# Moving three additions and a product of the MLP's residual to GpSimd, and VectorE's and TensorE's work on the next block forward

## The chip, the cores and the metric

One core of one Trainium2 chip runs the whole program. The metric is the device time of one execution, in microseconds (us). Before the change three runs took 3288.03, 3288.51 and 3295.23 us; their median is 3288.51 us. The engines are TensorE (PE in the profile, its weight loads apart as PEld), VectorE (DVE), ScalarE (ACT), GpSimd (POOL) and SyncE (SP), whose queue issues the transfers.

## The reference, cut to what matters

The input x is 8 sequences of 1024 rows of 256 values. The program computes an adaptive-layernorm layer: a Mamba-2 mixer, then the mixer's own two-layer MLP, then a gated feed-forward. The change is in the MLP. `mod` holds six vectors of 256 values per sequence.

```python
    out = y + residual                                   # y: the mixer's result; out is stored as o1
    h = layernorm(out, ln_w, ln_b)
    h = jax.nn.relu(h @ mlp_w1 + mlp_b1) @ mlp_w2 + mlp_b2     # 256 -> 1024 -> 256
    return h + out
...
    ga = (2 * (ga >= 0) - 1) * jnp.maximum(jnp.abs(ga), 0.25)  # one gate per sequence and column
    x = x + ga * _L0_attn_ref(...)                       # stored as x1, which the feed-forward reads
```

So for each row, x1 = x + ga * (relu(LN(o1) @ w1 + b1) @ w2 + b2 + o1). All values are float32; every matrix product is made of three products of rounded halves (high by high, high by low, low by high).

## The kernel before

Three stages run one after the other: the mixer, the MLP (function `mlp`) and the feed-forward. A few tables are made ahead of them. The MLP takes the 8192 rows in 16 blocks n = 0 to 15 of 512 rows. A block's rows of o1 lie in `ob[n % 2]` (mo in the profile) and those of x in `xb[n % 2]` (mx), both 128 partitions by 4 groups by 256 columns.

For one block the work goes as follows.

- SyncE loads o1, x and, for every second block, the gate (mgate). The load of block n + 2 is queued behind the store of x1 of block n, and waits until that store has landed (L1273). So the rows of block n + 1 are fetched when block n - 1 has ended.
- VectorE's `variances(n + 1)` takes the mean and variance of each row (L1398 to L1406), GpSimd's `power` raises them to -1/2 (L1388), and VectorE's `normalise(n + 1)` writes the normalised rows nrm (L1411).
- TensorE's `transposes(n + 1, k)` turns nrm, for column half k = 0 and 1, into the one PSUM bank `front` (L1310). ScalarE's `affine` reads it twice, for the value and its rounded high half; VectorE's `front_low` makes the low half al (L1417).
- First layer: for each of 8 tiles m of 128 hidden columns, TensorE makes 6 products of 512 columns in a PSUM bank mtile (three banks in turn). ScalarE writes the rounded relu hh (L1367) and the exact relu hf (L1371; three buffers, so hf of tile m waits until VectorE has used that of tile m - 3). VectorE writes the low half hl (L1430).
- Second layer: four accumulators macc, one for each group of 128 rows, 24 products of 256 columns each. An early part covers hidden tiles 0 to 5 for all four groups (18 products a group), a late part tiles 6 and 7 (6 a group).
- End of the block: VectorE adds b2 to ob (L1446), then each accumulator (L1454), multiplies by the gate (L1459) and adds the result to xb (L1463), which releases the store.

VectorE, TensorE, ScalarE and GpSimd each run their instructions in the order in which the code lists them; no scheduler reorders them. An instruction that waits holds back all behind it on its engine. In VectorE's loop over m, before the change, the b2 addition stands behind tile 1, `variances(n + 1)` behind tile 4 and `normalise(n + 1)` behind tile 7. In blocks 3 to 13 there is other work in the loop: 44 pieces of the feed-forward's weights are tested for being exact after rounding, one behind each of tiles 2 to 5 of a block. ScalarE rounds a piece (L1378) once VectorE has compared the previous one, and VectorE compares it (L1436); these blocks are called piece blocks below.

Of the kernel before, what the change touches and what calls it, by code (L numbers as in the profile page):

```python
# [5 lines left out]
ALU = mybir.AluOpType  # L6
# [7 lines left out]
P = 128  # L14
B, L, D = 8, 1024, 256
HALF = 512
NU = L // HALF
NC = HALF // P
KD = D // P
# [1178 lines left out]
def mlp(nc, ctx, sem, g):  # L1198
# [61 lines left out]
    with ExitStack() as own:  # L1260
# [44 lines left out]
        def _(pe):  # L1305
# [14 lines left out]
            for n in blocks:  # L1320
                for m in range(KF):
                    key = (n, m)
                    pe.wait_ge(tiles.free(key), tiles.used_before(0, key))
                    for k in range(KD):
                        if m == 0:
                            if n == 0 and k == 0:
                                pe.wait_ge(s_m1, 32)
                            pe.wait_ge(c_al.sem, c_al.at(0, KD * n + k + 1))
                        mm = product(tile[tiles.slot(key)][:], [w[:, k, m * P:(m + 1) * P] for w in wm1],
                                     [a[:, k, :] for a in (ah, al)], k == 0, k == KD - 1)  # L1330
                    mm.then_inc(tiles.full(key), 1)
                for ks in (range(EARLY), range(EARLY, KF)):
                    for c in range(NC):
                        if n == 0 and ks[0] == 0 and c == 0:
# [7 lines left out]
                                         [w[:, k, :] for w in wm2], k == 0, k == KF - 1)  # L1342
                        if ks[-1] == KF - 1:
                            mm.then_inc(sums[c].full(n), 1)
                        if ks[0] == 0 and c < KD and n + 1 < MLP_BLOCKS:
                            transposes(n + 1, c)
            pe.wait_ge(s_count, len(PIECES) + 1)
            key = blocks[-1]
            pe.wait_ge(fronts.free((key, 1)), fronts.used(0, (key, 1)))
# [34 lines left out]
        @block.gpsimd  # L1384
        def _(pool):
            def power(n):
                pool.wait_ge(c_stat.sem, c_stat.at(0, n + 1))
                pool.tensor_tensor(rstd[:], var[:], neg_half[:, 0:NC], ALU.pow).then_inc(c_rstd.sem, 1)  # L1388

            for n in blocks:  # L1390
                power(n)

        @block.vector
        def _(dve):
# [29 lines left out]
            for n in blocks:  # L1424
                s, b = n % 2, n // NU
                for m in range(KF):
# [10 lines left out]
                                                 in1=rounded[:].bitcast(F32), op0=ALU.add,  # L1437
                                                 op1=ALU.not_equal, accum_out=count[:, p:p + 1]).then_inc(s_count, 1)
                    if n + 1 < MLP_BLOCKS:
                        if m == 4:  # L1440
                            variances(n + 1)
                        if m == 7:
                            normalise(n + 1)
                    if m == 1:
                        dve.wait_ge(c_norm.sem, c_norm.at(0, n + 1))
                        dve.tensor_tensor(ob[s][:], ob[s][:], b2r[:].unsqueeze(1).to_broadcast([P, NC, D]), ALU.add)\  # L1446
                            .then_inc(c_base.sem, 1)
                if n + 1 < MLP_BLOCKS:
                    front_low(n + 1, 0)
                    front_low(n + 1, 1)  # L1450
                dve.wait_ge(c_base.sem, c_base.at(0, 2 * n + 1))
                for c in range(NC):
                    dve.wait_ge(sums[c].full(n), sums[c].filled(0, n))
                    dve.tensor_tensor(ob[s][:, c, :], acc[c][:, 0:D], ob[s][:, c, :], ALU.add)\  # L1454
                        .then_inc(sums[c].free(n), 1)
                for c in range(NC):
                    dve.wait_ge(sums[c].free(n), sums[c].used(0, n))
                dve.wait_ge(h_gate.full(b), h_gate.filled(0, b))
                dve.tensor_tensor(ob[s][:], ob[s][:], gate[b % 2][:].unsqueeze(1).to_broadcast([P, NC, D]), ALU.mult)\  # L1459
                    .then_inc(c_base.sem, 1)  # L1460
                dve.wait_ge(c_base.sem, c_base.at(0, 2 * n + 2))
                dve.wait_ge(h_x.full(n), h_x.filled(0, n))
                dve.tensor_tensor(xb[s][:], xb[s][:], ob[s][:], ALU.add).then_inc(c_x1.sem, 1)  # L1463
            dve.wait_ge(s_count, len(PIECES))
            dve.tensor_reduce(total[:], count[:], AX.X, ALU.add).then_inc(s_count, 1)
# [316 lines left out]
```

## Time and profile before

| | before |
|---|---|
| median of three runs | 3288.51 us |
| the profiled execution, and its span | 3288.03 us, 3286.2 us |
| busy over the span: PE, DVE, ACT, POOL | 2893.6, 2002.8, 1257.5, 782.2 us |
| mean granted TensorE clock of the span | 0.94 |
| the mixer stage | to about 1441 us |
| the MLP stage | about 1441 to 1898 us |
| the feed-forward | from about 1900 us to the end |

The span is the stretch from the first to the last instruction of the profiled execution. A matmul's time in a row is its own latency; matmuls overlap, so the pace is read from starts or from a window. A wait row names the engine that waited, the tile and line of the waiting instruction, and who released it. A granted clock of 1.00 is the full 2.4 GHz, and 0.5 is 1.2 GHz. In a timeline row the bracket gives the idle time just before, if there was any, and what ended it.

### The profile page before, as it was taken

What the parts mean: (1) busy time and instruction counts of PE and PEld (TensorE: products, weight loads), DVE (VectorE), ACT (ScalarE), POOL (GpSimd) and SP (SyncE); (2) the same over time, 40 slices, a digit from 0 to 9 for tenths busy, and PEclk for the clock granted to TensorE, in tenths of its full rate; (3) what the DMA queues carried; (4) which work ended last, traced back from release to release, by engine and by line L of the source; (5) the groups of instructions that cost most, each with busy time, mean ns of one, the idle gap of its engine ahead of it and who ended that gap; (6) DMA issues with size and microseconds to landing.
All of it is one profiled execution on the core that took longest, in us unless ns stands there. A gap on an engine that the chain in (4) does not pass through costs nothing. (4 is left out here: it accounts for less than half of the span.)

```text
span 3286.2 us, 46643 instructions
## 1 busy us (share of the span) xinstructions
PE 2893.6 (88%) x17254; PEld 2215.8 (67%) x17254; DVE 2002.8 (61%) x3954; ACT 1257.5 (38%) x1978; POOL 782.2 (24%) x748
## 2 busy tenths in 40 slices
PE   0588888888888888969988979999999999999999
PEld 0355555555555555558877868787878787878787
DVE  5799989999999999855666533333333333333333
ACT  0455555555555555534555422222222222222221
POOL 5033233333333333320000022222222222222222
PEclk6799989999998999989989989999999999999999
DMA  3000101010101010034211100000000000000000
GB/s 121 28 27 19 34 19 34 20 34 20 34 19 34 19 34 10 28 106 176 73 62 60 47 21 14 16 13 16 13 16 13 15 14 15 13 16 13 15 10 11
DMA packets 104860, 107.11 MB, mean 33 GB/s; under 512 B 35896, under 2 KB 98616, under 8 KB 102976
## 3 DMA queue, kind: packets, MB, share of 16 engines
q1 hardware_dynamic: 99520, 103.81, 9.7%
q8 instruction: 159, 2.61, 0.3%
q10 hardware_dynamic: 5120, 0.19, 0.1%
q14 instruction: 61, 0.50, 0.0%
HBM read 71.41 MB, written 40.94 MB: 34 GB/s over the span
## 5 line engine op out<-in xcount | busy, mean ns | idle before, releaser
L1575 PE MATMUL fbank<-hid,fw 128*128 128x512 f32 x4096 | 962.3, 395 | 0.0
L1575 PEld LDWEIGHTS fbank<-hid,fw 128*128 128x128 f32 x4096 | 765.7, 187 | 187.4
L1725 DVE TENSOR_TENSOR hid<-fhf,hid 128x512 fp32r<-128x512 f32 x384 | 265.4, 691 | 704.4 <-POOL hid L1682 704.4
L803 ACT ACTIVATE mh<-ebank 128x512 f32<-128x512 f32 x512 | 302.8, 601 | 587.9 <-PE ebank L658 587.1
L1682 POOL TENSOR_SCALAR hid<-fhf 128x512 fp32r<-128x512 f32 x384 | 270.6, 705 | 1044.3 <-ACT fhf L1654 760.7
L672 PE MATMUL yin<-mh,xpad 128*32 128x128 f32 x4096 | 345.6, 291 | 104.0 <-DVE mh L1094 102.9
L1094 DVE SCALAR_TENSOR_TENSOR mh<-mh,gm 128x512 f32<-128x512 f32 x512 | 397.0, 782 | 3.1 <-ACT mh L803 3.0
L672 PEld LDWEIGHTS yin<-mh,xpad 128*32 128x32 f32 x4096 | 198.1, 113 | 269.1 <-DVE mh L1094 146.4
L645 PE MATMUL ebank<-ah,win 128*128 128x512 f32 x640 | 246.5, 425 | 6.7 <-DVE al L988 3.6
L1042 DVE SCALAR_TENSOR_TENSOR xc<-cin,cw,xc 128x512 f32<-128x512 f32 x288 | 240.9, 837 | 0.3
L1654 ACT ACTIVATE fhf<-fbank,sh2c 128x512 f32<-128x512 f32 x128 | 88.0, 687 | 382.5 <-PE fbank L1575 382.5
L1598 PE MATMUL fbank<-fah,fw 128*128 128x512 f32 x512 | 205.1, 401 | 16.3 <-issue 12.5
L658 PE MATMUL ebank<-cright,cleft 102*128 102x512 bf16 x512 | 208.2, 407 | 8.6 <-ACT ecs L858 4.3
L1654 ACT ACTIVATE fhf<-fbank,sh1c 128x512 f32<-128x512 f32 x128 | 88.0, 688 | 320.8 <-PE fbank L1575 320.7
L1315 PE MATMUL macc<-wm,mhh 128*128 128x256 f32 x1024 | 202.0, 298 | 3.7 <-DVE mhl L1430 2.7
L1598 PE MATMUL fbank<-fal,fw 128*128 128x512 f32 x512 | 203.6, 398 | 0.0
L1645 ACT ACTIVATE sa<-fbank,s1c 128x512 f32<-128x512 f32 x128 | 88.2, 690 | 264.1 <-PE fbank L1598 241.8
L1315 PEld LDWEIGHTS macc<-wm,mhh 128*128 128x128 f32 x1024 | 170.3, 203 | 7.7 <-DVE mhl L1430 6.2
L899 POOL TENSOR_TENSOR rms<-ms,neg_half 128x1 f32<-128x1 f32 x64 | 88.3, 1380 | 336.7 <-DVE ms L1119 336.7
L1315 PE MATMUL mtile<-mah,wm 128*128 128x512 f32 x512 | 165.3, 398 | 1.0 <-DVE mal L1417 1.0
L907 POOL TENSOR_TENSOR yg<-yin_s,yoff_s 128x512 f32<-128x512 f32 x56 | 90.8, 1621 | 314.3 <-DVE yoff_s L1112 314.3
L645 PEld LDWEIGHTS ebank<-ah,win 128*128 128x128 f32 x640 | 122.6, 192 | 41.5 <-DVE al L988 9.7
(183 smaller groups left out, 4644.3 us busy)
## 6 DMA issues: line engine op xcount, KB each, us to landing
fx<-x_d SPq DMA_DIRECT2D x17, 512.0 KB, 3.9
xs<-in_x SPq DMA_DIRECT2D x16, 512.0 KB, 4.4
h_d<-in_h SPq DMA_DIRECT2D x16, 512.0 KB, 5.2
o_d<-o SPq DMA_DIRECT2D x16, 512.0 KB, 3.1
mo<-o_d SPq DMA_DIRECT2D x16, 512.0 KB, 3.8
mx<-in_x SPq DMA_DIRECT2D x16, 512.0 KB, 4.8
x_d<-mx SPq DMA_DIRECT2D x16, 512.0 KB, 2.8
fw<-h_d SPq DMA_DIRECT2D x2, 4096.0 KB, 14.9
```

Source lines behind the costliest of these rows:

```text
L645: mm = pe.matmul(o, left[a], right[c], start=(first and n == 0), stop=(last and n == 2))
L658: pe.matmul(fresh(key)[:], cleft[q // NC % 2][:, q % NC, :], cright[q % 2][:, G4 * i:G4 * (i + 1), :].rearrange("k h t -> k (h t)"), start ...
L672: mm = pe.matmul(yin[q % 2][row:row + 2 * HD, h // HQ, :], xpad[q % 2][:, h // 2, h % 2, :, :].rearrange("s w d -> s (w d)"), mh[h_mh.slot ...
L803: nc.scalar.activation(mh[h_mh.slot((q, i))][:].rearrange("s h t -> s (h t)"), tile(key)[:], ACT.Exp).then_inc(free(key), 1)
L1042: ins = dve.scalar_tensor_tensor(out=xc[j % 2][:, m, :], in0=cin[:, m, t:t + HALF], scalar=cw[:, m, t:t + 1], in1=xc[j % 2][:, m, :], op0= ...
L1094: dve.scalar_tensor_tensor(out=m_[:], in0=m_[:], scalar=1.0, in1=gm[q % 2][:].unsqueeze(1).to_broadcast([P, G4, P]), op0=ALU.min, op1=ALU. ...
L1315: mm = pe.matmul(o, left[i], right[j], start=(first and t == 0), stop=(last and t == 2))
L1575: mm = pe.matmul(bank[banks.slot(key)][:], w[:, k, m * P:(m + 1) * P].bitcast(dt), h[:, k, :].bitcast(dt), start=(k + n == 0), stop=(k == ...
L1598: mm = pe.matmul(bank[banks.slot(key)][:], w[:, k, m * P:(m + 1) * P].bitcast(dt), h[:, k, :].bitcast(dt), start=(k + n == 0), stop=(k == ...
L1654: nc.scalar.activation(hf[j % 3][:], bank[banks.slot(key)][:], ACT.Gelu, scale=s[:, m:m + 1]).then_inc(banks.free(key), 1)
L1682: pool.tensor_scalar(hid[i % 2][0][:, m, :], hf[j % 3][:], 1.0, 0.0, ALU.mult, ALU.add)\
L1725: dve.tensor_tensor(hid[i % 2][1][:, m, :], hf[j % 3][:], hid[i % 2][0][:, m, :].bitcast(F32), ALU.subtract).then_inc(c_lo.sem, 1)
```

## The change

Four things change in `mlp`, none elsewhere.

1. On VectorE, `variances(n + 1)` stands behind tile 1 instead of tile 4, and `normalise(n + 1)` behind tile 5 instead of tile 7.
2. On TensorE, the transposes of column half 0 stand between the two layers instead of behind the first group's early part; those of half 1 stay behind the second group's early part.
3. The residual is regrouped as x1 = (x + gate * (o1 + b2)) + gate * acc. The bracket is computed on GpSimd in three instructions over 128 x 1024 elements, queued behind `power(n + 1)`.
4. VectorE multiplies each accumulator by the gate into xb (four instructions of 128 x 256, one input in PSUM) and adds ob to xb (one of 128 x 1024). Before, it had the four, and three of 128 x 1024.

```diff
--- before.py
+++ after.py
@@ -1329,6 +1329,8 @@
                         mm = product(tile[tiles.slot(key)][:], [w[:, k, m * P:(m + 1) * P] for w in wm1],
                                      [a[:, k, :] for a in (ah, al)], k == 0, k == KD - 1)
                     mm.then_inc(tiles.full(key), 1)
+                if n + 1 < MLP_BLOCKS:
+                    transposes(n + 1, 0)
                 for ks in (range(EARLY), range(EARLY, KF)):
                     for c in range(NC):
                         if n == 0 and ks[0] == 0 and c == 0:
@@ -1342,8 +1344,8 @@
                                          [w[:, k, :] for w in wm2], k == 0, k == KF - 1)
                         if ks[-1] == KF - 1:
                             mm.then_inc(sums[c].full(n), 1)
-                        if ks[0] == 0 and c < KD and n + 1 < MLP_BLOCKS:
-                            transposes(n + 1, c)
+                        if ks[0] == 0 and c == 1 and n + 1 < MLP_BLOCKS:
+                            transposes(n + 1, 1)
             pe.wait_ge(s_count, len(PIECES) + 1)
             key = blocks[-1]
             pe.wait_ge(fronts.free((key, 1)), fronts.used(0, (key, 1)))
@@ -1387,8 +1389,22 @@
                 pool.wait_ge(c_stat.sem, c_stat.at(0, n + 1))
                 pool.tensor_tensor(rstd[:], var[:], neg_half[:, 0:NC], ALU.pow).then_inc(c_rstd.sem, 1)
 
+            power(0)
             for n in blocks:
-                power(n)
+                s, b = n % 2, n // NU
+                g_ = gate[b % 2][:].unsqueeze(1).to_broadcast([P, NC, D])
+                if n + 1 < MLP_BLOCKS:
+                    power(n + 1)
+                pool.wait_ge(h_o.full(n), h_o.filled(0, n))
+                pool.wait_ge(c_norm.sem, c_norm.at(0, n + 1))
+                pool.tensor_tensor(ob[s][:], ob[s][:], b2r[:].unsqueeze(1).to_broadcast([P, NC, D]), ALU.add)\
+                    .then_inc(c_base.sem, 1)
+                pool.wait_ge(c_base.sem, c_base.at(0, 3 * n + 1))
+                pool.wait_ge(h_gate.full(b), h_gate.filled(0, b))
+                pool.tensor_tensor(ob[s][:], ob[s][:], g_, ALU.mult).then_inc(c_base.sem, 1)
+                pool.wait_ge(c_base.sem, c_base.at(0, 3 * n + 2))
+                pool.wait_ge(h_x.full(n), h_x.filled(0, n))
+                pool.tensor_tensor(ob[s][:], ob[s][:], xb[s][:], ALU.add).then_inc(c_base.sem, 1)
 
         @block.vector
         def _(dve):
@@ -1437,29 +1453,20 @@
                                                  in1=rounded[:].bitcast(F32), op0=ALU.add,
                                                  op1=ALU.not_equal, accum_out=count[:, p:p + 1]).then_inc(s_count, 1)
                     if n + 1 < MLP_BLOCKS:
-                        if m == 4:
+                        if m == 1:
                             variances(n + 1)
-                        if m == 7:
+                        if m == 5:
                             normalise(n + 1)
-                    if m == 1:
-                        dve.wait_ge(c_norm.sem, c_norm.at(0, n + 1))
-                        dve.tensor_tensor(ob[s][:], ob[s][:], b2r[:].unsqueeze(1).to_broadcast([P, NC, D]), ALU.add)\
-                            .then_inc(c_base.sem, 1)
                 if n + 1 < MLP_BLOCKS:
                     front_low(n + 1, 0)
                     front_low(n + 1, 1)
-                dve.wait_ge(c_base.sem, c_base.at(0, 2 * n + 1))
+                dve.wait_ge(h_gate.full(b), h_gate.filled(0, b))
+                dve.wait_ge(c_base.sem, c_base.at(0, 3 * n + 3))
                 for c in range(NC):
                     dve.wait_ge(sums[c].full(n), sums[c].filled(0, n))
-                    dve.tensor_tensor(ob[s][:, c, :], acc[c][:, 0:D], ob[s][:, c, :], ALU.add)\
+                    dve.tensor_tensor(xb[s][:, c, :], acc[c][:, 0:D], gate[b % 2][:], ALU.mult)\
                         .then_inc(sums[c].free(n), 1)
-                for c in range(NC):
-                    dve.wait_ge(sums[c].free(n), sums[c].used(0, n))
-                dve.wait_ge(h_gate.full(b), h_gate.filled(0, b))
-                dve.tensor_tensor(ob[s][:], ob[s][:], gate[b % 2][:].unsqueeze(1).to_broadcast([P, NC, D]), ALU.mult)\
-                    .then_inc(c_base.sem, 1)
-                dve.wait_ge(c_base.sem, c_base.at(0, 2 * n + 2))
-                dve.wait_ge(h_x.full(n), h_x.filled(0, n))
+                dve.wait_ge(sums[NC - 1].free(n), sums[NC - 1].used(0, n))
                 dve.tensor_tensor(xb[s][:], xb[s][:], ob[s][:], ALU.add).then_inc(c_x1.sem, 1)
             dve.wait_ge(s_count, len(PIECES))
             dve.tensor_reduce(total[:], count[:], AX.X, ALU.add).then_inc(s_count, 1)
```

VectorE from the end of block 0 through block 1, before (mo_0 and mo_1 are the two buffers of o1, mhl the low halves, mstats, mmv and mvar the statistics of the next block, mnrm its normalised rows):

```order
L1454 TENSOR_TENSOR mo_0<-macc,mo_0 128x256 x4
L1459 TENSOR_TENSOR mo_0<-mo_0,mgate 128x1024
L1463 TENSOR_TENSOR mx<-mx,mo_0 128x1024
L1430 TENSOR_TENSOR mhl<-mhf,mhh 128x512 x2
L1446 TENSOR_TENSOR mo_1<-mo_1,b2r 128x1024
L1430 TENSOR_TENSOR mhl<-mhf,mhh 128x512 x3
L1398 BN_STATS mstats<-mo_0 128x6 x4
L1403 BN_AGGR mmv<-mstats 128x2 x4
L1406 TENSOR_SCALAR mvar<-mmv 128x4
L1430 TENSOR_TENSOR mhl<-mhf,mhh 128x512 x3
L1411 TENSOR_SCALAR mnrm<-mo_0,mmv,mrstd 128x256 x4
```

The same place of VectorE's order with the change:

```order
L1467 TENSOR_TENSOR mx<-macc,mgate 128x256 x4
L1470 TENSOR_TENSOR mx<-mx,mo_0 128x1024
L1446 TENSOR_TENSOR mhl<-mhf,mhh 128x512 x2
L1414 BN_STATS mstats<-mo_0 128x6 x4
L1419 BN_AGGR mmv<-mstats 128x2 x4
L1422 TENSOR_SCALAR mvar<-mmv 128x4
L1446 TENSOR_TENSOR mhl<-mhf,mhh 128x512 x4
L1427 TENSOR_SCALAR mnrm<-mo_0,mmv,mrstd 128x256 x4
```

The first statistics instruction, which waits for the load of the next block's o1, has moved ahead of three of the low halves, the normalising ahead of two, and three large instructions have become one.

TensorE at the end of the first layer of a block, before and then with the change (mtile is the first layer, mfront the transposes, macc the second layer):

```order
L1315 MATMUL mtile<-mah,wm 128x512 x2
L1315 MATMUL mtile<-mal,wm 128x512
L1315 MATMUL mtile<-mah,wm 128x512
L1315 MATMUL macc<-wm,mhh 128x256 x2
L1315 MATMUL macc<-wm,mhl 128x256
```

```order
L1315 MATMUL mtile<-mah,wm 128x512 x2
L1315 MATMUL mtile<-mal,wm 128x512
L1315 MATMUL mtile<-mah,wm 128x512
L1310 MATMUL mfront<-ident,mnrm 128x128 x4
L1315 MATMUL macc<-wm,mhh 128x256 x2
```

The 18 products of group 0's early part now stand behind the transposes instead of ahead of them.

GpSimd at the start of the MLP, with the change (before, the stage has nothing but sixteen L1388, mrstd, which is L1390 here):

```order
L1390 TENSOR_TENSOR mrstd<-mvar,neg_half 128x4 x2
L1400 TENSOR_TENSOR mo_0<-mo_0,b2r 128x1024
L1404 TENSOR_TENSOR mo_0<-mo_0,mgate 128x1024
L1407 TENSOR_TENSOR mo_0<-mo_0,mx 128x1024
L1390 TENSOR_TENSOR mrstd<-mvar,neg_half 128x4
```

Three large two-input instructions now follow each block's power.

## Rows read from the trace of the kernel before

**Rows 1.** Windows, MLP stage: busy PE, PEld, DVE, ACT, POOL; clock, DMA share, GB/s.
```profile
1455.00:1895.00 440.00, 400.02 (x2421) 358.83 (x2421) 262.02 (x553) 223.74 (x360) 20.86 (x15) 0.94 0.24 85
```

**Rows 2.** Waits of the stage: who waited for what, us, times, longest.
```profile
PE mfront L1310 <- DVE mnrm L1411: 49.7, 16, 15.6
...
DVE mstats L1398 <- DMA mo<-o_d: 4.4, 5, 1.0
```

**Rows 3.** Timeline, SyncE's queue: start, us, engine, line, transfer.
```profile
1484.73 0.40 SPq L1296 DMA_DIRECT2D x_d<-mx  x1
...
1620.03 0.38 SPq L1296 DMA_DIRECT2D x_d<-mx  x1
1622.81 0.37 SPq L1274 DMA_DIRECT2D mo<-o_d  x1
...
1647.98 0.38 SPq L1296 DMA_DIRECT2D x_d<-mx  x1
...
1874.27 22.89 SPq L1296 DMA_DIRECT2D x_d<-mx  x2
```

**Rows 4.** Timeline of TensorE at its transposes; bracket: idle before, releaser.
```profile
1633.03 1.12 PE L1310 MATMUL mfront<-ident,mnrm 128*128 128x128 f32 x4 [2.50 <-DVE mnrm L1411]
```

**Rows 5.** Windows after the transposes of three blocks, and of products alone.
```profile
1606.50:1609.20 2.70, 2.67 (x23) 2.67 (x24) 0.49 (x1) 1.45 (x2) 0.00 (x0) 1.00 0.00 0
1633.00:1637.10 4.10, 4.07 (x22) 4.07 (x23) 0.69 (x1) 1.45 (x2) 0.00 (x0) 0.60 0.00 0
1662.00:1667.00 5.00, 4.94 (x24) 4.95 (x24) 0.69 (x2) 1.45 (x2) 0.00 (x0) 0.50 0.00 0
1609.80:1616.80 7.00, 7.00 (x61) 7.00 (x60) 1.97 (x4) 1.43 (x2) 0.00 (x0) 1.00 0.01 2
```

**Rows 6.** Timeline of VectorE in that block.
```profile
1616.86 0.42 DVE L1454 TENSOR_TENSOR mo<-macc,mo 128x256 f32<-128x256 f32 x1 [0.28 <-PE macc L1315]
1617.51 1.23 DVE L1459 TENSOR_TENSOR mo<-mo,mgate 128x1024 f32<-128x1024 f32 x1 [0.23 <-DVE mo L1454]
1618.77 1.23 DVE L1463 TENSOR_TENSOR mx<-mx,mo 128x1024 f32<-128x1024 f32 x1
...
1620.96 0.69 DVE L1430 TENSOR_TENSOR mhl<-mhf,mhh 128x512 fp32r<-128x512 f32 x1 [0.36 <-ACT mhf L1371]
...
1627.13 1.40 DVE L1398 BATCH_NORM_STATS2 mstats<-mo 128x6 f32<-128x256 f32 x4
...
1629.17 0.69 DVE L1430 TENSOR_TENSOR mhl<-mhf,mhh 128x512 fp32r<-128x512 f32 x1
...
1631.60 1.37 DVE L1411 TENSOR_SCALAR mnrm<-mo,mmv,mrstd 128x256 f32<-128x256 f32 x4
```

**Rows 7.** DMA issues of the stage: KB each, median us to landing.
```profile
mo<-o_d SPq DMA_DIRECT2D x14, 512.0 KB, 3.8
```

**Rows 8.** Timeline of ScalarE in that block.
```profile
1625.77 0.63 ACT L1378 ACTIVATE rounded<-fw 128x512 fp32r<-128x512 f32 x1
```

**Rows 9.** Single lines: x count: ns min/median/max, first and last start.
```profile
L918 POOL TENSOR_TENSOR yl<-yg,yh x64: 1262/1285/2079, 170.9 to 1428.3; 128x512 fp32r<-128x512 f32 x64
...
L1682 POOL TENSOR_SCALAR hid<-fhf x384: 620/624/1176, 1920.9 to 3272.6; 128x512 fp32r<-128x512 f32 x192
...
L1667 POOL TENSOR_SCALAR fah<-faf x17: 1047/1048/1058, 1913.6 to 3243.2; 128x1024 fp32r<-128x1024 f32 x17
...
L1388 POOL TENSOR_TENSOR mrstd<-mvar,neg_half x16: 1017/1388/1412, 1447.1 to 1857.7; 128x4 f32<-128x4 f32 x16
...
L961 DVE TENSOR_SCALAR nrm<-res,mv,rstd x64: 400/409/1433, 97.4 to 1289.0; 128x256 f32<-128x256 f32 x64
```

**Rows 10.** Timeline of GpSimd, an earlier stage.
```profile
624.01 1.59 POOL L907 TENSOR_TENSOR yg<-yin_s,yoff_s 128x512 f32<-128x512 f32 x1 [0.88 <-DVE yoff_s L1112]
625.68 1.27 POOL L914 TENSOR_TENSOR yg<-yg,sz 128x512 f32<-128x512 f32 x1
```

**Rows 11.** Timeline of VectorE, the same moment.
```profile
624.39 3.35 DVE L961 TENSOR_SCALAR nrm<-res,mv,rstd 128x256 f32<-128x256 f32 x4
```

## The prediction, made before the changed kernel was run

> **What bounds the kernel now.** The change lies in the MLP stage, so the first view is its window: of 440 us TensorE is busy 400 and VectorE 262, GpSimd 21, at a granted clock of 0.94 [rows 1]. TensorE sets the pace, and what it lacks must be looked for in the waits. There is one large one: the transposes wait for the normalised rows of the next block, 16 times for 49.7 us in all [rows 2]; but for the first, longest wait that is some 2.3 us a block. The queue of SyncE gives the blocks: from the store of block 0 to that of block 14 it takes 1874.27 - 1484.73 = 389.5 us, 27.8 a block [rows 3]. The idle time also costs clock. In a block in which TensorE stayed at 1.00 after the transposes, 23 instructions took 2.70 us; after an idle time of 2.50 us [rows 4] as many took 4.1 at 0.60, and in another block 24 took 5.0 at 0.50 [rows 5]. At 0.50 the clock is 1.2 GHz. So a block has at most 2.5 + 1.4 = 3.9 us to give.
>
> Inside a block I count from Z, the moment when TensorE has ended the block before: Z = 1616.82 in the rows, just ahead of the last VectorE read of an accumulator [rows 6]. Before the change: low half 1 ends at Z + 4.8; the statistics start at Z + 10.3 and take 2.04 until the next low half; the normalised rows are there at 1631.60 + 1.37, Z + 16.15, and the transposes start at Z + 16.2 [rows 4, 6]. The store of the block before goes out at Z + 3.2 (1620.03), the load of o1 behind it at Z + 6.0 (1622.81) [rows 3], and this lands 3.8 us later [rows 7], Z + 9.8. That is only half a us before the statistics, and in 5 blocks they waited for it already, up to 1.0 us [rows 2]. This is the row on which the forecast turns: tile 4 is as early as the data allow.
>
> **What the change costs, part by part.**
>
> *The end of a block.* VectorE's last accumulator read ends at Z + 0.46; the two large instructions behind it, of 1.23 each with 0.23 ahead [rows 6], become one. The last addition ends at Z + 1.92 instead of Z + 3.18, 1.26 us sooner. TensorE does not wait for it, but the store does, and so does the load: o1 of the next block lands at Z + 8.5 instead of Z + 9.8.
>
> *The statistics behind tile 1.* VectorE reaches them at Z + 4.8 and waits to Z + 8.6. Behind them in its queue stand low halves 2 to 7, the compares and `normalise`. They last 2.04, to Z + 10.6. In a piece block four low halves and four compares follow, 4 x 0.61 + 4 x 0.69 = 5.2 us (the pace is 0.08 below the 0.69 of a row, and a compare has a second small read), and 1.37 for `normalise`. A compare waits for ScalarE's rounding of 0.63 [rows 8], and this for the compare before it; where these alternate, and where hf4 and hf5 stand behind the roundings, I count 0.9. Sum: 10.6 + 5.2 + 1.4 + 0.9 = Z + 18.1, two us later than before, although `normalise` has been moved up by two tiles. In a block without pieces it is 10.6 + 4 x 0.61 + 1.4 = Z + 14.5. TensorE meanwhile ends its first layer; tile 7 needs the bank of tile 4 and so hf4, at about Z + 13.8, but the transposes are later still, so that this costs nothing.
>
> *GpSimd's three instructions.* Behind `power` (1.39 us [rows 9]), so from about Z + 12.1, GpSimd runs three of 128 x 1024 with two inputs. None of that shape is in the trace. One input, 512 to 1024 columns, goes from 0.62 to 1.05, so 0.20 is fixed; two inputs take 1.26 at 512 [rows 9]; 2 x 1.06 + 0.20 = 2.33 us. The ends are 1.26 + 0.43 = 1.7, if a second half costs what it costs with one input, and twice the 1.59 of [rows 10], 3.2, if the waiting in that row doubles too. I take 2.33. GpSimd is otherwise idle and its result is wanted only at the end of the block, near Z + 30, so by busy time these are free.
>
> They are not free for VectorE. In the mixer, beside two such instructions of GpSimd [rows 10], four `tensor_scalar` of VectorE took 3.35 us [rows 11]; the same four take 1.37 when GpSimd rests [rows 6]. The line shows it too: median 409 ns, longest 1433 [rows 9]. So each GpSimd instruction, 1.27 of work, held VectorE for 0.99, that is for its length less 0.28. Here that makes 2.33 - 0.28 = 2.05 each, 6.15 for three. What is held are the low halves, the compares (two inputs in SBUF each) and `normalise`, all ahead of the transposes; GpSimd's chain runs from Z + 12.1 to about Z + 20. In a piece block some 0.25 of it falls into VectorE's own waits for ScalarE: 5.9. The ends are nothing and 3 x 3.2 = 9.6.
>
> The Trainium skill has a rule against this change (SBUF — State Buffer, Who interferes with whom): a GpSimd instruction that reads SBUF and a VectorE one with two SBUF inputs, or in a two-port mode, exclude each other for the whole instruction, and whoever starts first goes first. The rows above bear out the exclusion. By its full length, 2.33 instead of 2.05, the sum would be 3 x 0.28 x 15 = 13 us higher, some 3440.
>
> *The transposes, then all of the second layer.* In a piece block they start at 18.1 + 5.9 + 0.06 = Z + 24.05, without pieces at 14.5 + 6.15 + 0.06 = Z + 20.7. Before, TensorE needed from there 1644.77 - 1633.03 = 11.74 to the next Z (1647.98 less the 3.21 by which a store follows its Z [rows 3]), of it 1.4 of low clock, so 10.3. Now the 18 products that used to fill the wait stand behind it: 61 instructions take 7.00 [rows 5], 0.117 each, 2.1 us. That makes 12.4. For the clock I take 1.6 of the 1.4 to 2.3 that the rows show; the idle time, some 12 us, is longer than any of those. Nothing as the lower end. A piece block: 24.05 + 12.4 + 1.6 = 38.05. Another: 34.7.
>
> *Sum.* Blocks 1 to 14 hold 11 piece blocks and 3 others: 418.6 + 104.1 = 522.7, less 389.5, is +133. Block 0 is taken like another without pieces, 34.7 for 27.8: +7. Block 15 prepares nothing, and its end comes 1.3 sooner. +139. The profiled execution took 3288.0 (its span is 3286.2), half a us below the median: 3288 + 139 = 3427 us.
>
> **The rivals.**
>
> *A: faster.* The load does not hold the statistics, TensorE finds the rows ready at the end of the first layer, and 3.9 us a block go, for 15 blocks: -58, less 1 at the end, 3229. For it stands that the wait for `normalise` is real [rows 2]. Against it stands the landing. To break even the transposes must start at 16.2 - 2.1 = Z + 14.1, and with the chain above, unheld, the statistics at Z + 4.6; o1 comes at Z + 8.5. I give it 3%.
>
> *B: slower, but VectorE is not held.* If GpSimd is shut out instead until VectorE has normalised, or its chain falls elsewhere, piece blocks take 18.15 + 12.4 + 1.6 = 32.15 and others 28.55: 353.7 + 85.7 - 389.5 = +50; with block 0, +1, and the end -1, 3338. The long rows are only the few that met GpSimd; for a chain of low halves without a pause no row says who wins each time. 14%.
>
> *C: held longer.* GpSimd needs 3.2 and the clock costs 2.3: 3 x 0.87 + 0.7 = 3.3 a block more, 50 in all, 3477. The broadcast operands may be slower, but nothing in the rows says so. 8%.
>
> **How the numbers follow.** The forecast has 75%. Its own range is 3385 (GpSimd at 1.7 us: 3 x 0.63 x 15 = 28 less, and some of the clock) to 3460. The range goes down to B and up to C: 3335 to 3478, which leaves A, and half of what lies at both ends. A change of 0.2%, 6.6 us, is about what a measurement tells from none. Faster is A, 3%; 1% for no change, where A comes half true; slower 96%.
>
> **What the changed profile would show.** Right: VectorE's statistics wait for o1 in nearly every block, near 3.7 us each; the transposes' wait for mnrm is some 9 to 13 us a block, no longer 2.5; GpSimd's new lines take near 2.3 us, and low halves, compares or mnrm beside them 2 us more than 0.69; stores 38 us apart in piece blocks; the stage's clock well below 0.94. The VectorE wait alone with GpSimd's lines beside quick low halves would be B. Wrong altogether: stores less than 27 us apart, with no wait of VectorE for o1. If low halves are held yet the blocks keep below 33 us, TensorE was not waiting for them, and the step from VectorE to the transposes is what failed.

## The result, and the profile after

The changed kernel takes 3418.36 us, the median of four runs (3411.39 to 3423.02), against 3288.53 for the kernel before. The ratio is 1.039, with an interval of 1.0371 to 1.0408. The forecast was 3427; 139 us more had been forecast and 130 came. The profiled execution has a span of 3417.2 us against 3286.2.

The queue of SyncE, before [rows 3], gives the blocks of the MLP; columns are start, us, engine, line and transfer:

```profile
1489.12 0.40 SPq L1296 DMA_DIRECT2D x_d<-mx  x1
...
1745.32 0.38 SPq L1296 DMA_DIRECT2D x_d<-mx  x1
1748.11 0.37 SPq L1274 DMA_DIRECT2D mo<-o_d  x1
...
1782.88 0.38 SPq L1296 DMA_DIRECT2D x_d<-mx  x1
...
2005.12 22.89 SPq L1296 DMA_DIRECT2D x_d<-mx  x2
```

From the store of block 0 to that of block 14 it is now 516.0 us, not 389.5; the piece block shown takes 37.56 us. That is 126.5 of the 131 us of span. The rest is block 0, which takes 35.9 us instead of 28.4, less 1.5 at the end of the stage, less 1.6 because the stage began sooner in this execution.

What VectorE does in the block that starts at Z = 1743.57 (compare [rows 6]):

```profile
1751.90 1.41 DVE L1414 BATCH_NORM_STATS2 mstats<-mo 128x6 f32<-128x256 f32 x4 [3.50 <-DMA mo<-o_d]
...
1756.01 2.60 DVE L1452 SCALAR_TENSOR_TENSOR differs<-fw,rounded 128x512 f32<-128x512 f32 x1 [0.15 <-ACT rounded L1380]
...
1758.54 2.85 DVE L1446 TENSOR_TENSOR mhl<-mhf,mhh 128x512 fp32r<-128x512 f32 x1
1761.31 2.82 DVE L1452 SCALAR_TENSOR_TENSOR differs<-fw,rounded 128x512 f32<-128x512 f32 x1
...
1764.07 0.68 DVE L1446 TENSOR_TENSOR mhl<-mhf,mhh 128x512 fp32r<-128x512 f32 x1
...
1765.52 1.38 DVE L1427 TENSOR_SCALAR mnrm<-mo,mmv,mrstd 128x256 f32<-128x256 f32 x4
```

GpSimd in the same block:

```profile
1754.12 1.39 POOL L1390 TENSOR_TENSOR mrstd<-mvar,neg_half 128x4 f32<-128x4 f32 x1 [28.10 <-DVE mvar L1422]
1755.48 2.58 POOL L1400 TENSOR_TENSOR mo<-mo,b2r 128x1024 f32<-128x1024 f32 x1
1758.14 2.70 POOL L1404 TENSOR_TENSOR mo<-mo,mgate 128x1024 f32<-128x1024 f32 x1
1760.92 2.67 POOL L1407 TENSOR_TENSOR mo<-mo,mx 128x1024 f32<-128x1024 f32 x1
```

The two are to be read side by side. The statistics wait 3.50 us for the load. Then each GpSimd instruction has exactly one of VectorE's at its side that takes 2.60 to 2.85 us instead of 0.69, and ends some 0.55 us after it. As soon as the chain is over, at 1763.59, low halves and compares are at 0.68 again. Normalise ends at 1766.90, Z + 23.3; before it was Z + 16.15.

TensorE's start of the transposes (before [rows 4]), and the waits of blocks 1 to 14:

```profile
1766.95 0.90 PE L1310 MATMUL mfront<-ident,mnrm 128*128 128x128 f32 x3 [6.84 <-DVE mnrm L1427]
```

```profile
PE mfront L1310 <- DVE mnrm L1427: 103.6, 14, 9.6
...
DVE mstats L1414 <- DMA mo<-o_d: 50.4, 14, 3.8
...
PE mtile L1315 <- ACT mhf L1373: 42.8, 11, 4.1
```

TensorE waits 103.6 us for normalise in these 14 blocks and 42.8 for ScalarE's reading of tile 4, where [rows 2] had 49.7 for the first of these in the whole stage. In the block shown it first waits 3.81 us for tile 4's bank, goes on at 1757.18 (Z + 13.6), and then waits 6.84 for normalise: 10.7 us of idle time in all. The statistics wait in 14 blocks of 14, not in 5. Two windows, blocks 1 to 14 and the stretch behind one block's transposes; columns are the stretch, its length, busy (and count) of PE, PEld, DVE, ACT and POOL, granted clock, DMA share and GB/s:

```profile
1488.00:2004.00 516.00, 369.64 (x2130) 324.60 (x2129) 292.92 (x481) 202.51 (x324) 137.66 (x59) 0.86 0.19 65
1767.00:1773.60 6.60, 6.60 (x42) 6.60 (x43) 1.79 (x3) 1.63 (x3) 0.00 (x0) 0.71 0.00 0
```

The clock of the stage is 0.86 instead of 0.94 [rows 1], and behind the transposes it is part of the time at 1.2 GHz, as in [rows 5]. From the transposes to the next Z it takes 37.56 - 23.38 = 14.18 us.

### The profile page after: what moved, and what is told of

It is laid out like the page before. It is cut to its first block and busy times, and to the rows that moved or that the text cites. A ratio compares the mean times of both kernels' runs of the same rounds, so it can differ in the third digit from the quotient of the medians.

```text
span 3417.2 us, 46659 instructions
## 1 busy us (share of the span) xinstructions
PE 2913.7 (85%) x17254; PEld 2225.1 (65%) x17254; DVE 2058.8 (60%) x3922; ACT 1260.0 (37%) x1978; POOL 909.8 (27%) x796
## 5 line engine op out<-in xcount | busy, mean ns | idle before, releaser
L1315 PE MATMUL mtile<-mah,wm 128*128 128x512 f32 x512 | 179.6, 424 | 43.7 <-ACT mhf L1373 42.8
L1315 PEld LDWEIGHTS mtile<-mah,wm 128*128 128x128 f32 x512 | 103.3, 202 | 73.9 <-ACT mhf L1373 47.6
```

The costliest lines, as they stand in the source:

```text
L1315: mm = pe.matmul(o, left[i], right[j], start=(first and t == 0), stop=(last and t == 2))
```

## The experiments

The runs on the chip after the first ones came out some 8 to 10 us longer for the kernel before too (medians 3296.3 to 3299.0), so each variant is given as its ratio to the kernel before on the same chip, and in us as that ratio times 3288.5. "Stage" is the time from TensorE's first product of block 0 to its last of block 14, from the traces: 418.0 us before, 551.9 with the change.

The expectations weigh three theories, by letters of their own. H is the theory of the prediction: wait for the load, holds, second layer behind the transposes. N says that the holds cost nothing and the early wait for the load made the loss. C, which is not the C of the prediction, says that the new place of the transposes made most of it. Z is counted as in the prediction.

| variant | ratio and interval | us | stage |
|---|---|---|---|
| the change | 1.039 [1.0371, 1.0408] | 3417 | 551.9 |
| the change again, beside its last two variants | 1.0395 [1.0378, 1.0412] | 3418 | 552.1 |
| change, statistics and normalise back | 1.0399 [1.0381, 1.0416] | 3420 | 550.4 |
| change, GpSimd's chain after normalise | 1.0103 [1.0074, 1.0132] | 3322 | 456.3 |
| change, three buffers for o1 | 1.024 [1.0221, 1.0259] | 3367 | 503.5 |
| before, transposes moved | 1.0115 [1.0098, 1.0132] | 3326 | 458.6 |
| before, residual on GpSimd | 1.0278 [1.0255, 1.0301] | 3380 | 514.8 |
| before, statistics and normalise moved | 1.015 [1.0128, 1.0171] | 3338 | 465.2 |
| change without GpSimd's first instruction | 1.0316 [1.0297, 1.0334] | 3392 | 528.4 |
| change, GpSimd's instructions in quarters | 1.0269 [1.0252, 1.0287] | 3377 | 513.7 |
| buffers, early statistics, all on VectorE | 0.9835 [0.9817, 0.9853] | 3234 | 363.5 |
| the same with the residual on GpSimd | 0.9827 [0.9807, 0.9846] | 3232 | 364.1 |

### GpSimd's chain after normalise

```diff
-                pool.wait_ge(c_norm.sem, c_norm.at(0, n + 1))
+                pool.wait_ge(c_norm.sem, c_norm.at(0, min(n + 2, MLP_BLOCKS)))
```

> The changed kernel, but GpSimd's three instructions of block n wait until VectorE has normalised block n + 1. Their number and size are the same. H: no hold ahead of normalise, which ends at Z + 18.1 in a block with pieces and Z + 14.5 in the others, instead of 23.3 and 20.5; the holds then fall on low halves 6 and 7, which TensorE needs only some 9 us later. 5.2 x 11 + 6.0 x 4 = 81 less: 3337 us. N: 3418 us, as nothing else is changed. C: 3418 us.

Measured: 1.0103, 3322 us, 96 us less than the change; 81 had been expected. The same three instructions of the same size are there, only no longer ahead of normalise, and N and C both said that nothing would be won; both fall. VectorE, then GpSimd, then TensorE in the block with Z = 1602.86:

```profile
1616.42 0.69 DVE L1446 TENSOR_TENSOR mhl<-mhf,mhh 128x512 fp32r<-128x512 f32 x1 [0.45 <-ACT mhf L1373]
...
1619.32 1.38 DVE L1427 TENSOR_SCALAR mnrm<-mo,mmv,mrstd 128x256 f32<-128x256 f32 x4
...
1622.93 1.78 DVE L1433 TENSOR_TENSOR mal<-maf,mah 128x512 fp32r<-128x512 f32 x1 [1.03 <-ACT mah L1360]
```

```profile
1620.84 3.32 POOL L1400 TENSOR_TENSOR mo<-mo,b2r 128x1024 f32<-128x1024 f32 x1 [6.07 <-DVE mnrm L1427]
```

```profile
1620.76 0.66 PE L1310 MATMUL mfront<-ident,mnrm 128*128 128x128 f32 x4 [1.38 <-DVE mnrm L1427]
```

Normalise ends at Z + 17.8 here, 17.9 in most piece blocks, instead of 23.3: with the load still waited for, the holds in a piece block are worth 5.4 us on the way to TensorE. That is less than the 6.2 by which the three rows of the change are longer, since VectorE, when it is not held, waits for ScalarE itself: 0.97 us between the statistics and normalise here, 0.30 in the block of the change. In block 1, without pieces, it ends at Z + 14.2, where the change has 20.5. The hold has not vanished: it now falls on a low half al (1.78 us for 0.69), which TensorE needs only for the next block. And GpSimd's first instruction takes 3.32, since it waits for the two low halves that VectorE has ready. The 15 us beyond the expectation are partly clock: TensorE idles only 1.38 us ahead of the transposes shown, and from them to the end of that block it takes 30.31 - 17.90 = 12.4 us, the full clock, where the change needs 14.2. Other piece blocks need more, 13.3 us on average against 14.1 in the change; they run from 30.3 to 33.0 us.

### Three buffers for o1

```diff
-    ob = [sb(f"mo1_{j}", [P, NC, D]) for j in range(2)]
+    ob = [sb(f"mo1_{j}", [P, NC, D]) for j in range(3)]
...
                 sp.wait_ge(c_x1.sem, c_x1.at(0, n + 1))
                 sp.dma_start(x1_d[n // NU, rows_of(n), :].rearrange("(c p) d -> p c d", p=P), xb[n % 2][:])\
                     .then_inc(h_x.free(n), 16)
+                if n + 3 < MLP_BLOCKS:
+                    load_o(n + 3)
```

> The changed kernel with three buffers for o1 instead of two, and each load of o1 issued one block sooner, so that the statistics behind tile 1 find their rows. H: VectorE's waits for o1 (50.4 us in 14) go; the statistics start at Z + 4.9 instead of 8.3. Normalise ends at Z + 19.7 in a block with pieces and Z + 17.4 in the others, since the three holds stay: 3.6 x 11 + 3.1 x 3 = 49 less, 3369 us. N: without the wait the early places pay in full, TensorE finds the rows ready at the end of its first layer, and the kernel is at 3240 us or below. C: 3418 us.

Measured: 1.024, 3367 us, against 3369 expected. VectorE in the block with Z = 1623.71:

```profile
1628.45 1.40 DVE L1421 BATCH_NORM_STATS2 mstats<-mo 128x6 f32<-128x256 f32 x4
...
1635.12 2.82 DVE L1453 TENSOR_TENSOR mhl<-mhf,mhh 128x512 fp32r<-128x512 f32 x1
...
1642.07 1.38 DVE L1434 TENSOR_SCALAR mnrm<-mo,mmv,mrstd 128x256 f32<-128x256 f32 x4
```

The statistics start at Z + 4.7 without a wait, and normalise ends at Z + 19.7, as worked out. The load accounts for 48 us of stage, and no more: the holds stay. N falls for the second time.

### The transposes alone

```diff
+                if n + 1 < MLP_BLOCKS:
+                    transposes(n + 1, 0)
                 for ks in (range(EARLY), range(EARLY, KF)):
...
-                        if ks[0] == 0 and c < KD and n + 1 < MLP_BLOCKS:
-                            transposes(n + 1, c)
+                        if ks[0] == 0 and c == 1 and n + 1 < MLP_BLOCKS:
+                            transposes(n + 1, 1)
```

> The kernel before with only the new place of the transposes of half 0, ahead of the second layer. H: normalise still ends at Z + 16.15, and 18 products of 0.117 us now stand behind it instead of in the wait: 2.1 us a block, with some more low clock in the blocks without pieces: 15 x 2.1 + 3 = 34 more, 3322 us. N: the same within 10 us. C: most of the loss of 130 us, 3400 us or more.

Measured: 1.0115, 3326 us, where H had 3322 and C 3400 or more. Two stores:

```profile
1613.41 0.38 SPq L1296 DMA_DIRECT2D x_d<-mx  x1
1644.16 0.38 SPq L1296 DMA_DIRECT2D x_d<-mx  x1
```

A piece block takes 30.75 us, where normalise still ends at Z + 16.15. C falls.

### The residual on GpSimd alone

The diff is the one of the change for GpSimd and for the end of VectorE's block; the other places stay.

> The kernel before with only the regrouped residual: three instructions on GpSimd, the accumulators multiplied into mx, one large addition left on VectorE. Statistics, normalise and transposes stand where they stood. H: VectorE has 2 large instructions fewer (2.4 us a block), yet the three holds lie ahead of normalise, at about Z + 22.4 in a block with pieces and Z + 20.5 in the others instead of 16.15 and 15.1; the 18 products still fill part of the wait. 6.2 x 11 + 5.4 x 4 = 90 more: 3378 us. N: VectorE's saved work shortens the way to normalise or changes nothing: 3260 to 3290 us.

Measured: 1.0278, 3380 us, against 3378 expected by H and at most 3290 by N. VectorE in the block with Z = 1630.22:

```profile
1643.59 3.43 DVE L1444 TENSOR_TENSOR mhl<-mhf,mhh 128x512 fp32r<-128x512 f32 x2
1646.94 5.48 DVE L1425 TENSOR_SCALAR mnrm<-mo,mmv,mrstd 128x256 f32<-128x256 f32 x4
```

Normalise ends at Z + 22.2 (expected 22.4), where before the change it was Z + 16.15. VectorE has less to do than before the change, and the kernel is 91 us slower. That is the clearest case of the hold, since nothing stands ahead of normalise in VectorE's queue that did not before, and two large instructions fewer do: one at the end of the block before, and the addition of b2.

### Statistics and normalise alone

```diff
-                        if m == 4:
+                        if m == 1:
                             variances(n + 1)
-                        if m == 7:
+                        if m == 5:
                             normalise(n + 1)
```

> The kernel before with only the new places in VectorE's queue: statistics behind tile 1 (ahead of the b2 addition), normalise behind tile 5. H: VectorE waits for o1 to Z + 9.9, then the statistics, the b2 addition, four low halves and four compares stand ahead of normalise: Z + 20.6 in a block with pieces, Z + 17.0 in the others. 4.3 x 11 + 2.9 x 3 = 56 more, 3345 us. N (early places pay): 3230 to 3290 us.

Measured: 1.015, 3338 us, against 3345. An earlier place in the queue made normalise later; VectorE in the block with Z = 1604.36, where it ends at Z + 20.4 (expected 20.6):

```profile
1623.40 1.38 DVE L1411 TENSOR_SCALAR mnrm<-mo,mmv,mrstd 128x256 f32<-128x256 f32 x4
```

TensorE's and VectorE's waits from 1490 to 1820 us:

```profile
PE mtile L1315 <- ACT mhf L1371: 58.6, 9, 7.5
DVE mstats L1398 <- DMA mo<-o_d: 55.6, 11, 5.8
```

TensorE's wait has moved as well: it stands now in the first layer, for the bank of tile 4, because the rounding of a block's second piece waits for a compare that stands behind the statistics, and hf4 stands behind that rounding on ScalarE. So in the piece blocks H had the wrong path: it let normalise set the start of the transposes at Z + 20.6. They start at Z + 21.1 to 23.5 without a wait for normalise, and 10.2 us later the block is over, at the full clock, where before the change most piece blocks needed 11.6 to 12.8. Two errors of opposite sign cancel there, and that 3338 came so near to 3345 is in part luck.

### Statistics and normalise back, the rest of the change kept

```diff
-                        if m == 1:
+                        if m == 4:
                             variances(n + 1)
-                        if m == 5:
+                        if m == 7:
                             normalise(n + 1)
```

> The changed kernel, but with the statistics behind tile 4 and normalise behind tile 7 again; transposes and GpSimd's three instructions stay as changed. Counting from Z (end of the block before): H, the theory of the prediction (the statistics wait for the load, GpSimd's instructions hold VectorE's in front of normalise, TensorE starts the second layer only then): no wait for o1, statistics at Z + 10.3, GpSimd's chain from Z + 13.8, and three holds of some 2.07 us still ahead of normalise: it ends at about Z + 22.4 instead of Z + 23.3 in a block with pieces, and unchanged, Z + 20.5, in the others. 3418 - 11 x 0.9 = 3408 us. N, the rival that the holds cost nothing and the early wait for the load made the loss: normalise ends near Z + 16.2, 7 us less in each of 11 blocks, 3340 us. C, the rival that the new place of the transposes (18 products behind them, low clock) made most of it: nothing is won, 3418 us, with normalise done long before the transposes.

Measured: 1.0399, 3420 us; in time this is what C said, and not the 3408 of H. The trace, VectorE and then TensorE in the block with Z = 1681.92:

```profile
1692.03 1.40 DVE L1414 BATCH_NORM_STATS2 mstats<-mo 128x6 f32<-128x256 f32 x4
...
1695.28 3.43 DVE L1446 TENSOR_TENSOR mhl<-mhf,mhh 128x512 fp32r<-128x512 f32 x2
1698.64 5.49 DVE L1427 TENSOR_SCALAR mnrm<-mo,mmv,mrstd 128x256 f32<-128x256 f32 x4
```

```profile
1704.18 1.12 PE L1310 MATMUL mfront<-ident,mnrm 128*128 128x128 f32 x4 [11.06 <-DVE mnrm L1427]
```

The path is as H has it: no wait for the load, three holds (one in the two low halves, two in the four of normalise, 5.49 instead of 1.38), normalise at Z + 22.2 where 22.4 was expected. It is followed at once by the transposes, so that C, which wanted normalise done long before, falls. What H got wrong is how little of this reaches the time. The piece blocks take 36.9 us on average instead of 37.5, as 14.6 us follow the transposes and not 14.1; TensorE now idles for 11 us in one stretch. Block 0 takes 40.3 instead of 35.9. The two traces show where this comes from: the rows of block 1 are loaded at the start of the stage, so in block 0 the statistics wait for no load in either place. First the change (block 0 starts at 1451.50), then this run (at 1460.56):

```profile
1460.27 1.40 DVE L1414 BATCH_NORM_STATS2 mstats<-mo 128x6 f32<-128x256 f32 x4
```

```profile
1473.83 1.40 DVE L1414 BATCH_NORM_STATS2 mstats<-mo 128x6 f32<-128x256 f32 x4
```

The early place gives them 4.5 us there, normalise ends at Z + 21.5 instead of 25.1, and 14.3 instead of 15.2 us follow. H had left block 0 out. The sum is no gain.

### One GpSimd instruction fewer

```diff
-                pool.tensor_tensor(ob[s][:], ob[s][:], b2r[:].unsqueeze(1).to_broadcast([P, NC, D]), ALU.add)\
-                    .then_inc(c_base.sem, 1)
```

> The changed kernel without the first of GpSimd's three instructions: the addition of b2 to the residual is left out. H: each GpSimd instruction holds VectorE once ahead of normalise, for 2.05 to 2.2 us, so normalise ends 2.1 us sooner in each of 15 blocks, at Z + 21.2 with pieces and Z + 18.4 without: 32 less than the changed kernel. N: nothing changes. A third theory, that the hold is one wait whatever the number of instructions, also says that nothing changes.

This kernel leaves out b2, so its output is not the layer's. Measured: 1.0316, 3392 us, 26 less than the change on the same chip (1.0395), where 32 were expected. VectorE in the block with Z = 1632.38:

```profile
1644.79 2.60 DVE L1449 SCALAR_TENSOR_TENSOR differs<-fw,rounded 128x512 f32<-128x512 f32 x1 [0.15 <-ACT rounded L1380]
...
1647.33 2.85 DVE L1443 TENSOR_TENSOR mhl<-mhf,mhh 128x512 fp32r<-128x512 f32 x1
1650.10 0.68 DVE L1449 SCALAR_TENSOR_TENSOR differs<-fw,rounded 128x512 f32<-128x512 f32 x1
```

Two instructions are long, and the third is back at 0.68. Normalise ends at Z + 21.2 in the piece blocks and Z + 18.4 in the first of the others, as written, 2.1 us sooner. So the hold goes by instruction. Some of it is given back as low clock: the stretch behind the transposes is between 13.7 and 15.2 us, where the change has 13.7 to 14.3.

### The GpSimd instructions in quarters

```diff
-                pool.tensor_tensor(ob[s][:], ob[s][:], g_, ALU.mult).then_inc(c_base.sem, 1)
+                for c in range(NC):
+                    last = pool.tensor_tensor(ob[s][:, c, :], ob[s][:, c, :], gate[b % 2][:], ALU.mult)
+                last.then_inc(c_base.sem, 1)
```

(and the same for the two additions).

> The changed kernel with each of GpSimd's three instructions of 128 x 1024 split into four of 128 x 256. H with a hold by instruction: VectorE gets in between them, so no single hold is longer than some 0.8 us, but there are twelve. Each costs its length less about 0.28, 0.73 - 0.28 = 0.45 by the estimate from the rows, 5.4 us in all instead of 6.2: 15 x 0.8 = 12 less than the changed kernel. If GpSimd's fixed time is larger than the 0.2 taken so far, it comes out even or slower. If VectorE, once let in, kept GpSimd out until its own queue is empty, normalise would end near Z + 18 and 80 would go.

Measured: 1.0269, 3377 us, 41 less than the change; I had expected 12. VectorE and GpSimd in the block with Z = 1691.95:

```profile
1706.40 1.21 DVE L1457 SCALAR_TENSOR_TENSOR differs<-fw,rounded 128x512 f32<-128x512 f32 x1
...
1709.82 3.06 DVE L1432 TENSOR_SCALAR mnrm<-mo,mmv,mrstd 128x256 f32<-128x256 f32 x4
```

```profile
1703.85 4.36 POOL L1401 TENSOR_TENSOR mo<-mo,b2r 128x256 f32<-128x256 f32 x4
1708.28 3.65 POOL L1406 TENSOR_TENSOR mo<-mo,mgate 128x256 f32<-128x256 f32 x4
1712.00 3.73 POOL L1411 TENSOR_TENSOR mo<-mo,mx 128x256 f32<-128x256 f32 x4
```

A single hold is 0.52 us in such a compare (1.21 for 0.69), near the 0.45 expected. What I missed is the number: the two engines now take turns, each GpSimd instruction waits for one of VectorE's, the chain lasts until 1715.7 instead of ending well ahead of normalise, and when normalise ends at 1712.88 (Z + 20.9) the last addition has hardly begun. Nine of VectorE's instructions were held ahead of it, the four of normalise among them, for 3.8 us in all instead of 6.2. In the blocks without pieces normalise ends at Z + 16.5, four us sooner than with whole instructions.

### Two versions meant to beat both

Both have the three buffers, and in VectorE's queue

```diff
-                        if m == 4:
+                        if m == 1:
                             variances(n + 1)
-                        if m == 7:
+                        if m == 3:
                             normalise(n + 1)
```

with the transposes in their old place. The first keeps the residual on VectorE, with its b2 addition behind tile 7. The second has the change's residual on GpSimd, held back until low half 7 is made:

```diff
+                pool.wait_ge(c_hl.sem, c_hl.at(0, KF * (n + 1)))
```

> A version meant to beat both: the kernel before, all on VectorE, with three buffers for o1 and its load one block sooner, the statistics behind tile 1, normalise behind tile 3, and the b2 addition behind tile 7. H: statistics at Z + 4.9, normalise ends at about Z + 11, ahead of the end of group 0's early part (Z + 13.3), so TensorE neither idles nor loses its clock: a block takes 23.6 us instead of 27.8. 15 x 4.1 = 62 less, 3227 us. N and C say the same of the load, but C expects the low clock to stay for another reason: 3260 us.

> As the version that is meant to beat both (three buffers for o1, statistics behind tile 1, normalise behind tile 3, transposes in their old place), but with the change's regrouped residual on GpSimd, whose three instructions start when VectorE has made low half 7. H: the holds fall on the two low halves al of the next block and on nothing TensorE waits for; the chain ends near Z + 24, just when the first accumulator is read. The same as without GpSimd within 5 us, 3227 us, and not faster, as VectorE is not what bounds the block. If the holds still reach TensorE, 1 to 2 us a block more, 3250 us.

Measured: 0.9835 and 0.9827, 3234 and 3232 us, with intervals that overlap; both are faster than the kernel before, by 1.5 to 1.9%, and than the change by some 5.4%. Two stores of the first, and its window from 1490 to 1820 us, with the columns as above:

```profile
1608.13 0.38 SPq L1301 DMA_DIRECT2D x_d<-mx  x1
1632.39 0.38 SPq L1301 DMA_DIRECT2D x_d<-mx  x1
```

```profile
1490.00:1820.00 330.00, 325.07 (x2086) 289.31 (x2086) 231.83 (x501) 197.56 (x320) 19.44 (x14) 1.00 0.30 100
```

A piece block takes 24.27 us and any other 23.39, TensorE is busy 325 of 330 us, and its granted clock is 1.00 over the whole window. In the second version the hold can be seen doing no harm, VectorE and then GpSimd:

```profile
1622.35 5.24 DVE L1438 TENSOR_TENSOR mal<-maf,mah 128x512 fp32r<-128x512 f32 x2 [0.65 <-ACT mah L1365]
...
1629.94 1.42 DVE L1472 TENSOR_TENSOR mx<-macc,mgate 128x256 f32<-128x256 f32 x4 [2.36 <-POOL mo L1412]
```

```profile
1627.12 2.74 POOL L1412 TENSOR_TENSOR mo<-mo,mx 128x1024 f32<-128x1024 f32 x1
```

Two low halves take 5.24 us, and the accumulators then wait 2.36 for GpSimd's result; but the accumulators are wanted back by TensorE only in the next block's second layer, and a block still takes 24.27. The 5 to 7 us by which both miss 3227 come from the piece blocks, 24.27 and not 23.6, and from block 0, which takes 26.1 in the first version and 26.9 in the second. In a piece block TensorE ends its first layer there at Z + 11.7 and not 11.2, waiting for ScalarE's reading of tile 4, and waits 0.4 us more for its reading of the first transposes. Three buffers alone, with VectorE's queue as it was before the change, were not run, so these versions show what the buffer and the early places give together.

## Why the prediction was right, point by point

*What bounds the kernel.* The transposes' wait for normalise was the one large wait, and it has become larger. The 3.9 us a block that were said to be there at most were nearly there: the first of the two last versions takes 3.6 a block off the stage (418.0 less 363.5, over 15), 4.0 in a piece block (24.3 on average for 28.3). As an upper end 3.9 was too low, since some blocks before the change lost more clock than 1.4: from the transposes to the next Z they need up to 12.8 us, 2.5 more than at the full clock.

*The load.* The addition ends at Z + 1.72 (forecast 1.92; the 0.23 of waiting ahead of it also went), the statistics start at Z + 8.33 (8.6) after a wait of 3.5 us in every block. Removing only this gained 48 us of stage.

*VectorE's chain without the holds*: Z + 18.1 was forecast; the run with the late chain has 17.9, the 0.2 being the earlier start. Without pieces 14.5, and 14.2 to 14.5 measured.

*The holds.* 5.9 us in a piece block, 6.15 in another were forecast; 23.3 - 17.9 = 5.4 and 20.5 - 14.2 = 6.3 were measured. The price of one GpSimd instruction was 2.05 us of VectorE (2.33 less 0.28), and the three holds shown are 1.91, 2.16 and 2.13, 2.07 on average. The shortest rows, 2.34 us for L1407 in the change and 2.33 for L1400 with statistics and normalise back, bear out the 2.33. The rows of the block shown last 2.58 to 2.70, since GpSimd itself first waits for VectorE, so a hold is 0.5 to 0.7 shorter than such a row. That the 0.28, read off one meeting of two smaller instructions with four of VectorE's, fits so well is in part luck. What was mis-sized is what VectorE's own waits take back of the holds: 0.25 us forecast, 0.97 less 0.30 measured in the two blocks compared, so that 5.4 reach TensorE and not 5.9. By the rule of the Trainium skill (SBUF — State Buffer, Who interferes with whom), a GpSimd instruction that reads SBUF and a VectorE one with two inputs in SBUF exclude each other for the whole instruction. The trace agrees: each of VectorE's three that stood beside a GpSimd instruction ended only after it, by 0.55 us. The 13 us more that its full length would have given did not come, as each of the three starts 0.4 to 0.5 us after GpSimd's and would have taken 0.69 by itself.

*The second layer behind the transposes.* 12.4 + 1.6 = 14.0 forecast, 14.2 measured in the block shown and 14.1 on average; the run with the late chain has 12.4 where the clock stays full. The 18 products moved behind the wait had been priced at 2.1 us a block; alone they cost the 38 us of the transposes' run, 2.5 a block with what the clock adds.

*A sign that missed.* The transposes were to wait 9 to 13 us a block for normalise. They wait 6.84 in the piece block shown and 7.4 on average; the rest of the idle time, 3.8 us, stands ahead of tile 7, for the bank of tile 4. The prediction had this wait (to Z + 13.8, measured 13.6) and rightly gave it no price of its own, but left it out of the sign.

*The sum.* Piece blocks 37.5 (forecast 38.05), others 34.4 (34.7), so 516.0 for the fourteen against 522.7. Block 0 lost 7.4 (forecast 7, but with a wrong base of 27.8, where it was 28.4), the end gained 1.5. Of the miss of 9 us, 6.7 lie in these fourteen, 5.8 of them in the piece blocks: 0.5 us eleven times, the size of the miss in the holds. Another 1.6 is that the stage began sooner in this execution.

*The rivals of the prediction.* B's mechanism, that VectorE is not held, is refuted in the trace of the change, and its number came within 16 us where it was made true, with the chain behind normalise: 3338 forecast, 3322 measured. A's 3229 is what the two last versions come to, once the rows of o1 are there early, at 3234 and 3232. C did not occur: an instruction that nothing holds takes 2.33 us and not 3.2, and the broadcast operands cost nothing that can be seen.

*The parts do not add up.* On the stage, the three parts alone cost 40.6 (transposes), 96.8 (GpSimd) and 47.2 (statistics), 184.6 together, and the change costs 133.9. By the traces 35 of these 51 us lie in the piece blocks: there the parts add 2.5, 6.0 and 4.0 us to the 28.3 of before, and the change 9.2, which is 3.2 less. Normalise's end shows the same 3.2: GpSimd alone moves it by 6.1 and the statistics alone by 4.3, the change by 7.2. Most of it can be read off the rows, though no run separates it. With the regrouped residual the load lands at Z + 8.3 and not at Z + 9.8, and the addition of b2, 1.2 us, is gone from VectorE's queue, where in the statistics' run it stands ahead of normalise.

## What to carry to other kernels

Before an instruction is moved forward in an engine's queue, look when its data land: an in-order engine that reaches it early waits with all that stands behind it, and here that turned two tiles' head start into a later result. An idle GpSimd is not free work: each of its two-input instructions kept VectorE's two-input ones waiting for most of its length, so its chain must be placed where VectorE has nothing that anybody waits for. Get the data early, with one more buffer; then the early places pay, and with the chain so placed it does not matter who does the additions.

## What the hardware showed that was not expected

Splitting GpSimd's instructions into quarters made each of its three steps 3.65 to 4.36 us long instead of 2.6 to 2.7, and yet the kernel 41 us faster, since the two engines then alternate: the hold is one of VectorE's instructions for each of GpSimd's, and short ones spread it beyond the point that matters. And the low clock does not simply grow with the idle time: the stretch behind the transposes took 12.4 us at full clock, on average 14.1 after 3.8 and 6.8 us of idle time, 14.4 after 5.0 us (transposes moved alone), and 14.6 after 11 us in one piece.
